# The inverse norms of the queries: into the rotated queries by 0/1 matmuls, instead of into the exponentials' scale

## The chip, the cores and the metric

The kernel runs on all 8 cores of one Trainium2 chip. Each core takes two of the 16 sequences (B = 2, T = 128 tokens, D = 128 features) and does the whole network on them; the cores exchange nothing. The metric is the device time in microseconds (us) of the slowest core. Engines are called as in the profile: PE (TensorE matmul), PEld (its weight load), DVE (VectorE), ACT (ScalarE), POOL (GpSimd), SP (SyncE, which starts the transfers).

## What is computed

The network has four stages with residuals: a cross attention with a state-space convolution ("x0"), a mixture of 8 experts, a second cross attention ("x1"), and six layers of a local-attention transformer, in which more than half of the time is spent. The change sits in the last stage, whose attention is, per layer, cut to what matters:

```python
def l2norm(t):
    return t / jnp.maximum(jnp.linalg.norm(t, axis=-1, keepdims=True), 1e-12)
def attn_layer(x, Wqkv, qs, ksc, Wo):          # 16 heads of 64
    q, k, v = split heads of (x @ Wqkv)
    q = l2norm(q) * qs
    k = l2norm(k) * ksc
    q = q * cos * scale + rotate_half(q) * sin * scale
    k = k * cos * inv + rotate_half(k) * sin * inv
    out = local_attention(q, k, v)              # windows of 32, softmax(8 q k + mask) v
    return out.transpose(0, 2, 1, 3).reshape(b, n, INNER) @ Wo
for i in range(6):
    x = attn_layer(shift_tokens(x), ...) + x
    x = ffn_layer(shift_tokens(x), ...) + x     # layernorm, W1, a * gelu(gate), W2
```

The inverse norm of a query row is one number per token and head. It may be multiplied into the query before the scores, or into the scores afterwards.

## The kernel before, in words

The six layers times two sequences make 12 **units** (UNITS). The two sequences alternate, so that unit n+1 (the other sequence) can be prepared while unit n is in its softmax and feed-forward part. Nothing schedules at run time: each engine executes a list of steps that is written out by hand, one loop per engine (`for h in range(2, UNITS + 3)`, with `new`, `mid`, `old`, `late` for units h to h-3), and waits on semaphores (`done[...]`) for what other engines make. An engine that waits holds up everything behind it in its own list. Setup, x0, the experts and x1 stand ahead of the loop as a straight list of calls per engine.

One unit goes through these steps (line numbers are the profile's):

- `rows_of` (PE L1036) makes query and key rows into the PSUM tile pC, in four pieces qB, qA, kB, kA of 128x512; two banks hold them, so a piece waits until its bank's last reader is done. `squared` (ACT L1290) squares each piece, `multiplied` (DVE L1606, 128x1024) multiplies it with the rotary tables, `turned` (POOL L639) adds the two halves of the rotation.
- `squares_summed` (PE L1052) sums the squares per head, `norms_inverted` (DVE L1613 to L1622) makes the inverse square roots rnT by Newton steps.
- Keys: `key_norms_spread` (PE L1061) copies each inverse norm over its head's rows by a matmul with a 0/1 matrix, `keys_normed` (DVE L1640, 128x1024) multiplies it in.
- Queries: `query_norms_turned` (PE L1068) transposes rnT, and `query_norms_out` (DVE L1632) copies the inverse norms into rq, one column per head, with the tokens on the partitions.
- `scores` (PE L991, L997) writes mask and scores of 16 heads into pA and pB, four groups g of four heads. `maxima` (DVE L1669, L1673) takes the row maxima mx of a group and makes nm = -mx * rq. `exps` (ACT L1297) makes, head by head, exp(rq * score + nm), with the sum of the row into psums. `sums_inverted` (DVE L1685), `probs` (POOL L644) divide by the sums.
- `probs_turned` (PE L1074) with its copies (ACT L1305), `values` (PE L1043, two pieces v1 and v0, copies ACT L1259), `outputs` (PE L1088), `attended_out` (ACT L1311), `projected` (PE L1095).
- Feed-forward: `attended` (DVE L1692), `shifted` (PE L1101, L1102), `moments_out` and `root_of_variance` (DVE L1697 to L1702, POOL L657), `normed` (DVE L1646), `normed_turned` (PE L1117), `normed_out` (DVE L1653), `next_residual` (PE L1110, L1111), `gate_up` and `linear_up` (PE L972, L979), `gelus` (ACT L1271), `gated` (DVE L1663), `down_turned` and `down` (PE L1014, L1022), and the next unit's xsT (ACT L1282).

```python
dve.tensor_reduce(mx[:, in_group(g)], chunks(group(g)), AX.X, ALU.max)
dve.scalar_tensor_tensor(nm[:, in_group(g)], mx[:, in_group(g)], -1.0, rq[:, n % 2, in_group(g)], ALU.mult, ALU.mult)
for h in range(4 * g, 4 * g + 4):
    act.activation(prob[:, h, :], group(g)[:, ...], ACT.Exp, bias=nm[:, h:h + 1], scale=rq[:, n % 2, h:h + 1], accum_out=psums[:, h:h + 1])
```

Of the kernel before, what the change touches and what calls it, by code (L numbers as in the profile page):

```python
# [24 lines left out]
ALU = mybir.AluOpType  # L25
ACT = mybir.ActivationFunctionType
AX = mybir.AxisListType
# [4 lines left out]
T = 128  # L32
# [59 lines left out]
N_SETUP, N_FIRST, N_CONST = 3, 5, 9  # L92
# [85 lines left out]
def flamingo(nc, a, out):  # L178

    with ExitStack() as ctx:  # L180
# [39 lines left out]
        key_heads = sb("key_heads_sb", [128, 4, 128])  # L220
        LC = sb("LC", [128, DEPTH, L_ALL])
# [121 lines left out]
        def blocks(p):  # L343
# [14 lines left out]
        rq = sb("rq", [T, 2, NH])  # L358
        mx = sb("mx", [T, NH])
# [23 lines left out]
                "v1": pC[:, 1, :], "kr": pC[:, 0, :], "qr": pC[:, 1, 0:T], "O0": pD[:, 0, :], "O1": pD[:, 1, :], "y": pD[:, 0, 0:D], "sh": pD[:, 0, D:2 * D],  # L383
# [101 lines left out]
        def _(sp):  # L485
# [16 lines left out]
            sp.dma_start(key_heads[:], a["key_heads"].rearrange("p (c m) -> p c m", c=4)).then_inc(ldc, 16)  # L502
            sp.dma_start(LC[:], a["l1_cols"].rearrange("p (l c) -> p l c", l=DEPTH)).then_inc(ldc, 16)
# [19 lines left out]
        def _(pool):  # L523
# [156 lines left out]
            f0_affine(1)  # L680
            f0_out_root(1)
            f0_out_affine(1)
            route_root(1)
            context_spread(0)
            x1_root(0)
            context_spread(1)
            layer_tables(0, 0)
            x1_probs(0)
            layer_tables(0, 1)
            layer_tables(1, 0)  # L690
            x1_root(1)
            x1_out_root(0)
            turned(0, 0, 0)
            turned(0, 0, 1)
            x1_probs(1)
            layer_tables(1, 1)
            turned(0, 1, 0)
            turned(0, 1, 1)
            later_tables(0)
            x1_out_root(1)  # L700
            probs(0, 1)
            probs(0, 2)
            probs(0, 0)
            turned(1, 0, 1)
            probs(0, 3)
            turned(1, 1, 0)
            attended_kept(0)
            later_tables(1)
            root_of_variance(0)
            turned(1, 1, 1)  # L710
            turned(1, 0, 0)

            for h in range(2, UNITS + 3):
                new, mid, old, late = h, h - 1, h - 2, h - 3
                if mid < UNITS:
                    probs(mid, 1)
                if new < UNITS:
                    turned(new, 0, 1)
                if mid < UNITS:
                    probs(mid, 2)  # L720
                    probs(mid, 0)
                if new < UNITS:
                    turned(new, 0, 0)
                if mid < UNITS:
                    probs(mid, 3)
                if new < UNITS:
                    turned(new, 1, 1)
                if mid < UNITS:
                    attended_kept(mid)
                    root_of_variance(mid)  # L730
                if new < UNITS:
                    turned(new, 1, 0)
# [4 lines left out]
        def _(pe):  # L737
# [244 lines left out]
            def scores(n):  # L982
# [4 lines left out]
                pe.wait_ge(done["qaddA"], n + 1)  # L987
                pe.wait_ge(done["qaddB"], n + 1)
# [12 lines left out]
            def next_turned(n):  # L1001

                pe.wait_ge(V5e.sem, V5e.at("xn", n))
                pe.wait_ge(done["rq"], n)
# [99 lines left out]
            def next_residual(n):  # L1104

                pe.wait_ge(done["xab"], n + 1)
                if n + B < UNITS:
                    pe.wait_ge(done["rq"], n + B)
# [9 lines left out]

            x0_values(0)
            x0_turned(0)  # L1120
            x0_keys(0)
            x0_values_film(0)
            x0_values(1)
            x0_values_film(1)
            x0_queries(0)
            x0_scores(0)
            x0_turned(1)
            x0_keys(1)
            kernel_rows()
            x0_queries(1)  # L1130
# [17 lines left out]
            context(0)  # L1148
# [5 lines left out]
            expert_down(0, 0)  # L1154
            route_bias(0)
            expert_up(0, 3)
            expert_down(0, 1)
            f0_down(1)
            expert_up(0, 4)
            expert_down(0, 2)  # L1160
            expert_up(0, 5)
            expert_down(0, 3)
            expert_up(0, 6)
            expert_down(0, 4)
            expert_up(0, 7)
            route_turned(1)
# [1190 lines left out]
```

## Time and profile before

| | |
|---|---|
| median of 3 runs | 474.62 us (473.65 to 475.89) |
| time of the profiled execution | 475.43 us |
| span of its slowest core (core 2) | 473.5 us; the cores' spans go from 467.9 us |
| busy share of that span | PE 76%, DVE 62%, ACT 58%, POOL 38% |

The profile page is of one execution, on its slowest core; the time of a run holds the span and some 2 us around it. In the trace an operation has a start, a length and, where its engine stood idle ahead of it, the idle time with what ended it. The chain of waits follows back from the last instruction to what released it, so its pieces add up to the span; a busy engine that isn't in the chain costs nothing at that place.

### The profile page before, as it was taken

The page shows a single profiled execution, that of the slowest core. Times are in us where ns is not written, and L with a number is a line of the kernel's source. Part 1 is how long each engine was busy: PE and PEld are TensorE (multiplying, and loading weights), DVE is VectorE, ACT ScalarE, POOL GpSimd, SP SyncE. Part 2 cuts the span into 40 slices and gives each one's busy share as a digit, 9 for nine tenths or more (in the row PEclk, how much of TensorE's full clock was granted, in tenths as well). Part 3 has the DMA queues.
Part 4 walks back from the last instruction along what each step waited for, and adds up shares of the span by engine and source line. Part 5 has one row for each costly group of instructions (what it writes and reads, how often), then busy time and mean ns, then how long its engine had stood idle before and what let it go on. Part 6 is the DMA issues. An engine that isn't in the chain of part 4 may idle for free.

```text
span 473.5 us, 10304 instructions; the slowest of 8 cores (467.9 to 473.5 us)
## 1 busy us (share of the span) xinstructions
PE 360.0 (76%) x3692; PEld 290.0 (61%) x3704; DVE 294.6 (62%) x792; ACT 276.6 (58%) x809; POOL 182.1 (38%) x191
## 2 busy tenths in 40 slices
PE   0161934698987869889897979797989898888584
PEld 0021823398874658667676767676767677676473
DVE  0879676535365766575757576767676667676502
ACT  4942100266563348494949595858585867767652
POOL 0128101314342725463636354454534252515220
PEclk9999999999898798999999999999999999999955
DMA  6995000000006000000600041003200230000000
GB/s 125 291 325 214 5 1 0 0 1 3 2 0 228 0 2 1 2 1 1 226 6 1 1 171 61 1 1 112 119 1 1 70 161 1 0 2 3 0 1 11
DMA packets 4165, 25.53 MB, mean 54 GB/s; under 512 B 939, under 2 KB 2196, under 8 KB 3092
## 3 DMA queue, kind: packets, MB, share of 16 engines
q1 hardware_dynamic: 4116, 24.88, 15.6%
q8 instruction: 30, 0.49, 0.4%
q14 instruction: 19, 0.16, 0.1%
HBM read 24.75 MB, written 0.13 MB: 53 GB/s over the span
## 4 chain that ended last, share of the span: by engine, by line
PE 42%; issue 22%; POOL 14%; DVE 12%; ACT 6%; DMA 2%; SPq 1%; POOLq 0%; DVEq 0%; ACTq 0%
PE pA L997 5%; ACT arena L1297 4%; PE pD L1095 4%; PE pC L1043 4%; POOL arena L644 4%; PE pD L1088 4%; DVE arena L1606 4%; POOL arena L639 3%; PE pD L972 2%; PE pC L1052 2%; PE pD L890 2%; PE pC L1061 2%; PE pD L979 2%; PE pB L900 2%; DVE mx L1669 2%
## 5 line engine op out<-in xcount | busy, mean ns | idle before, releaser
L644 POOL TENSOR_TENSOR arena<-arena,rsum 128x512 f32<-128x512 f32 x48 | 49.5, 1039 | 83.8 <-DVE rsum L1685 83.5
L639 POOL TENSOR_TENSOR arena<-arena 128x512 f32<-128x512 f32 x48 | 60.9, 1270 | 25.5 <-DVE arena L1606 25.5
L1036 PE MATMUL pC<-xsT,WL 128*128 128x128 f32 x384 | 52.9, 287 | 17.8 <-DVE arena L1606 13.0
L1036 PEld LDWEIGHTS pC<-xsT,WL 128*128 128x128 f32 x384 | 46.7, 195 | 24.4 <-issue 20.8
L1606 DVE TENSOR_TENSOR arena<-pC,tables 128x1024 f32<-128x1024 f32 x48 | 56.6, 1219 | 5.8 <-ACT arena L1290 5.8
L1297 ACT ACTIVATE arena<-pA,nm,rq 128x128 f32<-128x128 f32 x96 | 43.0, 474 | 2.4 <-DVE nm L1673 2.4
L1297 ACT ACTIVATE arena<-pB,nm,rq 128x128 f32<-128x128 f32 x96 | 43.4, 493 | 0.0
L1669 DVE TENSOR_REDUCE mx<-pA 128x4 f32<-128x512 f32 x24 | 16.5, 688 | 23.9 <-PE pB L997 23.9
L1259 ACT COPY arena<-pC 128x512 f32<-128x512 f32 x24 | 14.7, 611 | 23.8 <-PE pC L1043 23.8
L1271 ACT ACTIVATE gate<-pD,LC 128x128 f32<-128x128 f32 x36 | 10.6, 365 | 30.6 <-PE pD L972 30.6
L1290 ACT ACTIVATE arena<-pC 128x512 f32<-128x512 f32 x48 | 26.8, 620 | 2.7 <-PE pC L1036 2.7
L997 PEld LDWEIGHTS pA<-arena 32*128 32x128 f32 x384 | 22.4, 186 | 5.1 <-issue 5.1
L1095 PE MATMUL pD<-WL,arena 128*128 128x128 f32 x192 | 25.4, 287 | 0.0
L1088 PE MATMUL pD<-arena 128*64 128x128 f32 x384 | 25.3, 288 | 0.0
L1043 PE MATMUL pC<-WL,xsT 128*128 128x512 f32 x48 | 25.3, 608 | 0.0
L651 POOL TENSOR_TENSOR x_attended_b<-x_attended,B 128x128 f32<-128x128 f32 x12 | 5.5, 454 | 51.3 <-DVE x_attended L1692 51.3
L997 PE MATMUL pA<-arena 32*128 32x128 f32 x384 | 24.6, 276 | 0.0
L997 PE MATMUL pB<-arena 32*128 32x128 f32 x384 | 24.6, 276 | 0.0
L1095 PEld LDWEIGHTS pD<-WL,arena 128*128 128x128 f32 x192 | 23.1, 197 | 2.2 <-ACT arena L1311 1.9
L1452 ACT ACTIVATE arena<-pD,CO 128x128 f32<-128x128 f32 x64 | 18.1, 368 | 10.7 <-PE pD L890 6.2
L1074 PE MATMUL pB<-ident_sb,arena 128*128 128x128 f32 x96 | 17.1, 304 | 9.3 <-POOL arena L644 9.3
L1088 PEld LDWEIGHTS pD<-arena 128*64 128x64 f32 x384 | 22.3, 144 | 2.2 <-issue 2.2
(323 smaller groups left out, 931.9 us busy)
## 6 DMA issues: line engine op xcount, KB each, us to landing
WL<-w_l SPq DMA_DIRECT2D x6, 2624.0 KB, 11.4
arena<-mw SPq DMA_DIRECT2D x1, 2048.0 KB, 17.9
WL<-mw SPq DMA_DIRECT2D x1, 2048.0 KB, 23.7
W<-w SPq DMA_DIRECT2D x1, 972.0 KB
R<-r SPq DMA_DIRECT2D x1, 840.0 KB, 11.8
W<-w SPq DMA_DIRECT2D x1, 568.0 KB, 13.3
rope_sb<-rope SPq DMA_DIRECT2D x1, 384.0 KB
B<-l_b SPq DMA_DIRECT2D x1, 384.0 KB
```

Source lines behind the costliest of these rows:

```text
L639: pool.tensor_tensor(r[:, 4 * x + 1 + half, :], r[:, 4 * x + 1 + half, :], r[:, 4 * x + 3 * (1 - half), :], ALU.add).then_inc(done[f"{name ...
L644: pool.tensor_tensor(prob[:, 4 * g:4 * g + 4, :], prob[:, 4 * g:4 * g + 4, :], rsum[:, in_group(g)].unsqueeze(2).to_broadcast([T, 4, T]), ...
L997: ins = pe.matmul(group(g)[:, 128 * c:128 * c + 128], r[at, 1 + half, c, :], r[at, 5 + half, c, :], start=False, stop=(c == 3 and half == ...
L1036: ins = pe.matmul(bank[name][:, 128 * c:128 * c + 128], weight(n, W_QKV + x * INNER + 512 * half + 128 * c, 128), xsT[:], start=True, stop ...
L1043: pe.matmul(bank[f"v{j}"], xsT[:], weight(n, W_QKV + 2 * INNER + 512 * j, 512), start=True, stop=True).then_inc(done[f"v{j}"], 1)
L1088: ins = pe.matmul(bank[f"O{j}"][o:o + E, at:at + T], v[:, n % 2, E * h:E * h + E], probT[:, h, :], start=True, stop=True)
L1095: ins = pe.matmul(bank["y"], oT[:, c, :], weight(n, W_O + D * c, D), start=(c == 0), stop=(c == 7))
L1290: act.activation(sq[:, 2 * x + half, :], bank[name[0] + name[1]], ACT.Square).then_inc(done[name[0] + "sq" + name[1]], 1)
L1297: ins = act.activation(prob[:, h, :], group(g)[:, 128 * (h % 4):128 * (h % 4) + 128], ACT.Exp, bias=nm[:, h:h + 1], scale=rq[:, n % 2, h:h ...
L1452: ins = act.activation(gT[e % 2][:, c, :], pD[:, e % 2, 128 * c:128 * c + 128], ACT.Gelu, bias=co("mb1", 4 * e + c))
L1606: dve.tensor_tensor(out_, src, tab, ALU.mult).then_inc(done[f"{name}m{b}"], 1)
L1669: dve.tensor_reduce(mx[:, in_group(g)], chunks(group(g)), AX.X, ALU.max).then_inc(dve_own.sem, dve_own.step("done"))
```

## The change

The queries are treated as the keys are. Four matmuls with a new 0/1 matrix `query_heads` (`query_norms_spread`) copy the inverse norms of the queries over their heads' rows, in place of the transpose, and a product of 128x1024 on DVE (`queries_normed`, done["qn"]) multiplies them into the rotated queries, in place of the small copy to rq. The scores then wait for qn, the exponentials take no scale, and one reduction with a negation writes nm, in place of the reduction to mx and the product with rq. The new constant is loaded beside the others. The lists of all engines are written in another order, also those of setup, experts and x1.

```diff
-            def query_norms_turned(n):
+            def query_norms_spread(n):
                 pe.wait_ge(done["newt"], n + 1)
                 pe.wait_ge(done["vo1"], n + 1)
-                pe.transpose(bank["qr"], rnT[:], ident[:]).then_inc(done["qr"], 1)
+                for c in range(4):
+                    ins = pe.matmul(bank["qr"][:, 128 * c:128 * c + 128], query_heads[:, c, :], rnT[:], start=True, stop=True)
+                ins.then_inc(done["qr"], 1)
...
-            def query_norms_out(n):
+            def queries_normed(n):
                 dve.wait_ge(done["qr"], n + 1)
-                dve.wait_ge(done["e3"], max(n - 1, 0))
-                dve.wait_ge(done["neg3"], max(n - 1, 0))
-                dve.tensor_copy(rq[:, n % 2, :].rearrange("p (g c) -> p g c", c=4), bank["qr"].rearrange("p (c r) -> p r c", r=32)[:, 0:4, :]).then_inc(done["rq"], 1)
+                dve.wait_ge(done["qaddA"], n + 1)
+                dve.wait_ge(done["qaddB"], n + 1)
+                q = turns_of[n % 2][:, 1:3, :]
+                dve.tensor_tensor(q, q, bank["qr"].unsqueeze(1).to_broadcast([128, 2, 4 * T]), ALU.mult).then_inc(done["qn"], 1)
...
-                    ins = act.activation(prob[:, h, :], group(g)[:, 128 * (h % 4):128 * (h % 4) + 128], ACT.Exp, bias=nm[:, h:h + 1], scale=rq[:, n % 2, h:h + 1],
+                    ins = act.activation(prob[:, h, :], group(g)[:, 128 * (h % 4):128 * (h % 4) + 128], ACT.Exp, bias=nm[:, h:h + 1],
                                          accum_out=psums[:, h:h + 1])
...
                 dve.wait_ge(done["S"], n + 1)
-                dve.tensor_reduce(mx[:, in_group(g)], chunks(group(g)), AX.X, ALU.max).then_inc(dve_own.sem, dve_own.step("done"))
-                dve.wait_ge(dve_own.sem, dve_own.turn)
-                dve.wait_ge(done["rq"], n + 1)
                 dve.wait_ge(done[f"e{g}"], n)
-                dve.scalar_tensor_tensor(nm[:, in_group(g)], mx[:, in_group(g)], -1.0, rq[:, n % 2, in_group(g)], ALU.mult, ALU.mult).then_inc(done[f"neg{g}"], 1)
+                dve.tensor_reduce(nm[:, in_group(g)], chunks(group(g)), AX.X, ALU.max, negate=True).then_inc(done[f"neg{g}"], 1)
...
             x0_centre(0)
             inverse_of_a()
-            x0_keys_spread(0)
             numerators()
             input_factors()
+            x0_keys_spread(0)
             row_factors()
+            row_cosines()
             x0_in(1)
-            row_cosines()
...
             expert_acc(0, 4)
             route_centre(1)
-            route_top(1)
             expert_acc(0, 5)
             expert_acc(0, 6)
-            route_weights(1)
+            route_top(1)
             expert_acc(0, 7)
```

The last two pieces of the diff are of DVE's list, in the setup and in the experts. Three places show how the lists move.

**PE, a unit of the loop, from the projection of one unit to the gate of its feed-forward part.** Line 1043 is the values, 1061 and 1068 the spreads (before, 1068 is the transpose), 1101/1102 the shift, 1117 the transpose of the normed rows. Before:

```order
L1095 MATMUL pD<-WL,arena 128x128 x8
L1101 MATMUL pD<-x_attended,shift_sb 128x64
L1102 MATMUL pD<-x_attended,ident_sb 128x64
L1043 MATMUL pC<-WL,xsT 128x512
L1061 MATMUL pC<-rnT,key_heads_sb 128x128 x4
L1068 MATMUL pC<-ident_sb,rnT 128x128
L1117 MATMUL pD<-ident_sb,xn 128x128
L1110 MATMUL pC<-ident_sb,x_attended_b 64x128
L1111 MATMUL pC<-shift_sb,x_attended_b 64x128
L972 MATMUL pD<-xnT,WL 128x128 x3
```

and after, where the values stand at 1042, the spreads at 1068 and 1060:

```order
L1096 MATMUL pD<-WL,arena 128x128 x8
L1042 MATMUL pC<-WL,xsT 128x512
L1102 MATMUL pD<-x_attended,shift_sb 128x64
L1103 MATMUL pD<-x_attended,ident_sb 128x64
L1042 MATMUL pC<-WL,xsT 128x512
L1068 MATMUL pC<-rnT,query_heads_sb 128x128 x4
L1060 MATMUL pC<-rnT,key_heads_sb 128x128 x4
L1118 MATMUL pD<-ident_sb,xn 128x128
L1111 MATMUL pC<-ident_sb,x_attended_b 64x128
L1112 MATMUL pC<-shift_sb,x_attended_b 64x128
L972 MATMUL pD<-xnT,WL 128x128 x3
```

Between projection and gate there are now both pieces of the values (before, v0 stood between the transposes of the probabilities and the sums of squares, far ahead of the projection) and eight instead of five instructions of spreading.

**ACT, a unit of the loop, from the next rows' copy to the copies of the turned probabilities.** Line 1297 (1298 after) is the exponentials, pB holding groups 2 and 3, pA groups 1 and 0; 1290 (1291) is the squares of the next unit. Before:

```order
L1282 COPY xsT<-pC 128x128
L1297 ACTIVATE arena,psums<-pA,nm,rq 128x128 x4
L1290 ACTIVATE arena<-pC 128x512 x2
L1297 ACTIVATE arena,psums<-pB,nm,rq 128x128 x4
L1297 ACTIVATE arena,psums<-pA,nm,rq 128x128 x4
L1290 ACTIVATE arena<-pC 128x512 x2
L1297 ACTIVATE arena,psums<-pB,nm,rq 128x128 x4
```

and after:

```order
L1283 COPY xsT<-pC 128x128
L1298 ACTIVATE arena,psums<-pB,nm 128x128 x4
L1291 ACTIVATE arena<-pC 128x512
L1298 ACTIVATE arena,psums<-pA,nm 128x128 x4
L1291 ACTIVATE arena<-pC 128x512
L1298 ACTIVATE arena,psums<-pA,nm 128x128 x4
L1291 ACTIVATE arena<-pC 128x512
L1298 ACTIVATE arena,psums<-pB,nm 128x128 x4
L1291 ACTIVATE arena<-pC 128x512
```

The exponentials read no rq, and one square of the next unit follows each group, in place of two after every second of them.

**PE, from x1's last softmax to the first unit's scores.** Line 1036 (1035 after) is unit 0's query and key rows, 948 x1's transposed probabilities of sequence 1, 958 and 965 (the same in both) its outputs and its projection. Before:

```order
L1036 MATMUL pC<-xsT,WL 128x128 x16
L948 MATMUL pD<-ident_sb,tables 77x128 x8
L948 MATMUL pA<-ident_sb,tables 77x128 x8
L1052 MATMUL pC<-arena,heads_sum_sb 32x128 x16
L958 MATMUL pB<-arena 32x128 x16
L1043 MATMUL pC<-WL,xsT 128x512
L965 MATMUL pB<-W,arena 128x128
L1043 MATMUL pC<-WL,xsT 128x512
L1061 MATMUL pC<-rnT,key_heads_sb 128x128 x4
L1068 MATMUL pC<-ident_sb,rnT 128x128
L991 MATMUL pA<-band_sb,identb_sb 128x512 x2
```

and after:

```order
L948 MATMUL pA<-ident_sb,tables 77x128 x8
L948 MATMUL pD<-ident_sb,tables 77x128 x8
L958 MATMUL pB<-arena 32x128 x16
L965 MATMUL pB<-W,arena 128x128
L1035 MATMUL pC<-xsT,WL 128x128 x16
L1051 MATMUL pC<-arena,heads_sum_sb 32x128 x16
L1042 MATMUL pC<-WL,xsT 128x512 x2
L1068 MATMUL pC<-rnT,query_heads_sb 128x128 x4
L1060 MATMUL pC<-rnT,key_heads_sb 128x128 x4
L990 MATMUL pA<-band_sb,identb_sb 128x512 x2
```

Unit 0's rows stood ahead of x1's transposed probabilities of sequence 1, and stand behind its projection now. ACT's and DVE's lists move in the same way: unit 0's squares and its rotary products come after x1's last copy and last residual sum.

## Rows read from the trace of the kernel before

**Rows 1.** Timeline of PE: the mask matmul that opens the scores, units 0 and 11.

```profile
170.64 0.38 PE L991 MATMUL pA<-band_sb,identb_sb 128*128 128x512 bf16 x1 [1.50 <-DVE arena L1640]
...
441.18 0.38 PE L991 MATMUL pA<-band_sb,identb_sb 128*128 128x512 bf16 x1
```

**Rows 2.** Chain of waits, one period of the loop: start us, us, what.

```profile
337.76 0.02 issue
...
338.13 0.43 PE pD L1101 x2
...
339.70 0.89 PE pC L1061 x8
...
340.77 0.23 PE pD L1117
...
346.01 0.02 issue
...
355.26 0.66 PE pA L1074 x4
355.92 0.86 PE pC L1043 x2
...
362.26 0.02 issue
```

**Rows 3.** Timeline of ACT in the same period: start us, us, what, xcount.

```profile
342.48 0.89 ACT L1271 ACTIVATE gate<-pD,LC 128x128 f32<-128x128 f32 x3 [2.15 <-PE pD L972]
...
346.82 0.27 ACT L1282 COPY xsT<-pC 128x128 f32<-128x128 f32 x1 [1.95 <-PE pC L1015]
346.99 0.46 ACT L1297 ACTIVATE arena<-pA,nm,rq 128x128 f32<-128x128 f32 x1
347.34 0.20 ACT L1297 ACTIVATION_READ_ACCUMULATOR arena<-pA,nm,rq 128x1 f32 x1
...
348.74 1.10 ACT L1290 ACTIVATE arena<-pC 128x512 f32<-128x512 f32 x2
```

**Rows 4.** Groups by line: one 128x1024 product and one gelu, mean ns.

```profile
L1640 DVE TENSOR_TENSOR arena<-arena,pC 128x1024 f32<-128x1024 f32 x12 | 14.7, 1222 | 1.6 <-PE pC L1061 1.1
...
L1271 ACT ACTIVATE gate<-pD,LC 128x128 f32<-128x128 f32 x36 | 10.6, 365 | 30.6 <-PE pD L972 30.6
```

**Rows 5.** Timeline of DVE and POOL in the same period.

```profile
349.44 2.36 DVE L1606 TENSOR_TENSOR arena<-pC,tables 128x1024 f32<-128x1024 f32 x2 [0.37 <-ACT arena L1290]
...
351.94 1.27 POOL L639 TENSOR_TENSOR arena<-arena 128x512 f32<-128x512 f32 x1 [1.74 <-DVE arena L1606]
...
353.17 2.04 POOL L644 TENSOR_TENSOR arena<-arena,rsum 128x512 f32<-128x512 f32 x2
```

**Rows 6.** Timeline from x1's last softmax to unit 0's scores.

```profile
151.00 2.02 PE L1036 MATMUL pC<-xsT,WL 128*128 128x128 f32 x16 [0.46 <-ACT xsT L1282]
...
153.67 1.28 ACT L1478 ACT_TABLE_LOAD   x1
...
154.66 3.04 PE L1036 MATMUL pC<-xsT,WL 128*128 128x128 f32 x16 [1.64 <-DVE arena L1606]
...
163.79 0.29 DVE L1613 TENSOR_SCALAR ss<-pC 128x128 f32<-128x128 f32 x1 [1.51 <-PE pC L1052]
...
166.72 0.49 PE L965 MATMUL pB<-W,arena 128*128 128x128 f32 x2 [0.84 <-ACT arena L1489]
166.99 0.29 DVE L1622 SCALAR_TENSOR_TENSOR rnT<-rh,rnT 128x128 f32<-128x128 f32 x1
```

**Rows 7.** Windows: busy time of PE, PEld, DVE, ACT, POOL, then PE's clock.

```profile
155.00:160.00 5.00, 3.76 (x21) 3.31 (x20) 4.35 (x6) 2.28 (x3) 4.28 (x4) 0.59 0.00 0
```

**Rows 8.** Timeline of the setup: POOL's wait for `x0_in(1)`.

```profile
32.37 1.46 POOL L169 TENSOR_TENSOR N<-N,minus_half 128x1 f32<-128x1 f32 x1 [17.31 <-DVE N L162]
```

**Rows 9.** Timeline of the experts: two up-projections that waited for DVE.

```profile
116.51 1.13 PE L900 MATMUL pB<-WL,arena 128*128 128x128 f32 x8 [1.16 <-DVE XD L2022]
118.17 1.85 PE L900 MATMUL pB<-WL,arena 128*128 128x128 f32 x8 [0.54 <-DVE XD L2022]
```

More of the change, by code:

```diff
@@ L715, in _ @@
                 if mid < UNITS:
+                    probs(mid, 2)
                     probs(mid, 1)
+                if new < UNITS:
+                    turned(new, 0, 0)
+                if mid < UNITS:
+                    probs(mid, 0)
+                    probs(mid, 3)
                 if new < UNITS:
@@ L1154, in _ @@
             expert_down(0, 0)
+            context(0)
             route_bias(0)
@@ L1214, in _ @@
                 if 0 <= late < UNITS:
+                    probs_turned(late, 3)
+                    outputs(late, 0)
+                    outputs(late, 1)
+                    projected(late, 0)
+                    projected(late, 1)
+                if old < UNITS:
+                    values(old, 1)
+                if 0 <= late < UNITS:
                     shifted(late)
                 if old < UNITS:
-                    values(old, 1)
+                    values(old, 0)
+                    query_norms_spread(old)
                     key_norms_spread(old)
-                    query_norms_turned(old)
                 if 0 <= late < UNITS:
@@ L1566, in _ @@
                 if old < UNITS:
-                    exps(old, 1)
-                if mid < UNITS:
-                    squared(mid, 0, 0)
-                    squared(mid, 0, 1)
+                    x_out_turned(old)
+                if 0 <= late < UNITS:
+                    exps(late, 2)
                 if old < UNITS:
-                    exps(old, 2)
-                    exps(old, 0)
-                if mid < UNITS:
-                    squared(mid, 1, 0)
-                    squared(mid, 1, 1)
@@ new lines, in _ @@
+                if old < UNITS:
+                    squared(old, 0, 0)
+                if 0 <= late < UNITS:
+                    exps(late, 0)
+                if old < UNITS:
+                    squared(old, 1, 1)
+                if 0 <= late < UNITS:
+                    exps(late, 3)
+                if old < UNITS:
+                    squared(old, 1, 0)
+                if 0 <= late < UNITS:
+                    probs_turned_out(late, 1)
+                    probs_turned_out(late, 0)
+                    probs_turned_out(late, 2)
+                    probs_turned_out(late, 3)
+                    attended_out(late, 0)
+                    attended_out(late, 1)
@@ L1588, in _ @@
+                if old < UNITS:
+                    values_out(old, 1)
+                    values_out(old, 0)
+                if 0 <= late < UNITS:
+                    gelus(late)
+                if old < UNITS:
                     gelu_table(old)
                 if mid < UNITS:
-                    values_out(mid, 1)
-                if old < UNITS:
-                    gelus(old)
-                    exp_table(old)
+                    exp_table(mid)
         @block.vector
@@ L2266, in constants @@
             spread[c, 4 + i, c, i] = 1
+            spread_q[c, i, c, i] = 1
     return {
         "ident": np.eye(128, dtype=np.float32),
-        "heads_sum": sums.reshape(128, 64), "key_heads": spread.reshape(128, 512),
+        "heads_sum": sums.reshape(128, 64), "key_heads": spread.reshape(128, 512), "query_heads": spread_q.reshape(128, 512),
         "band": band,
```

259 lines of the change are left out of this document (110 added, 149 removed), and 2 rows, old and new, of the table done.

## The prediction

> **What bounds the kernel now.** I read the page first, then the starts of the scores in the timeline, the chain of waits over one period, the timelines of ACT, DVE and POOL in that period, and at last the places ahead of the loop where the lists move. PE is the busiest engine, with 76% of the span. The mask matmul of unit 0 starts at 170.64 us and that of unit 11 at 441.18 [rows 1]: eleven periods take 270.54 us, 24.6 each, so a tenth in the period is worth 1.1 us. Both the loop and the straight part of 170 us ahead of it count.
>
> In the chain of waits a period falls into two halves [rows 2]. **Half A**, from the end of the projection (337.76) to the end of the scores (346.01), is 8.25 us and is PE's own work almost throughout. **Half B**, from there to the end of the next projection (362.26), is 16.25 us: it begins with maxima, exponentials and squares on ACT, goes through DVE's rotary products and POOL's turning and dividing, and ends with PE from the transposes of group 0 (355.26) on. The two are 24.50 us, so they stand for the mean well. The profiled execution took 475.43 us, 0.8 over the median of 474.62; the sum is made against it, and 0.8 is taken off at the end.
>
> **Half A.** Before, the transpose of the normed rows ends 3.24 us after the projection (340.77 + 0.23 - 337.76). Now PE has on this way: v1 0.86 (the price of v0 in [rows 2]), the shift 0.43, v0 0.86, the queries' spread 0.89 (it has the keys' shape), the keys' spread 0.89, the transpose 0.23: 4.16. The old transpose of the inverse norms, and the wait of 0.37 ahead of the shift that v1 now fills, are gone. That is 0.92 later. The query product, 1.22 [rows 4], can start when its spread ends at 3.05 and ends at about 4.35; the residual's matmuls wait for it, since its bank is theirs, and start some 0.05 behind the 4.16 they would otherwise have had. The copy of the turned rows has to queue behind the same product on DVE. The keys' product of 1.22 follows that copy and ends at about 5.8, when PE is still in the gate matmuls: it lies beside them, and if it didn't, up to 1.2 would be added. All else in the half stays: **+0.98**.
>
> **Half B, the exponentials.** Four exponentials with their four reads of the accumulator go from 346.99 to 348.74 [rows 3], 0.44 each. From one exponential's start to its read are 0.35 (346.99 to 347.34), from the read to the next some 0.09. No row shows an exponential without a scale pointer and with an accumulator. The nearest is gelu, the same tile size with a bias pointer alone: three take 0.89 [rows 3] with 365 ns for one [rows 4], so one starts 0.26 after the other. One bound of the saving is nothing (what makes the exponential longer might be the accumulation). The other is a step of 0.26, with the read hidden as well. I take the gelu's 0.26 plus the 0.09 of the read, a step of 0.355, since gelu is the nearest row and differs in just these two things: 0.083 saved on each. The page "ScalarE: Activation LUTs" of the Trainium skill (section "What ACT_TABLE_LOAD costs") gives about 93 ns for each pointer operand of this kind. By it the 104 exponentials counted below would save some 1 us more in all than by the rows.
>
> The product with rq that goes from the maxima saves nothing: the first exponential has to come behind the copy of the next rows, which starts at 346.82 [rows 3], and that waits for PE, not for the maxima. The later groups' maxima lie beside exponentials.
>
> With the new order I count from the scores' end (0). Exponentials of group 2 from 0.98 to 2.40; square qB to 2.90 (squares follow at 0.5, half of 1.0 between 348.74 and the next exponential); group 1 to 4.32; square qA, 0.6, to 4.92; its rotary product, 1.22, to about 6.25 with the hand-over; POOL's turn 1.27 [rows 5] to 7.65; then the dividing of group 0, 1.02 (2.04 for two [rows 5]), to 8.67; the transposes of group 0 start at 8.72. Before they started 9.25 after the scores. The bank order holds: kB's product ends near 8.2, so the sums of squares, which write its bank, don't wait. From there to the end of the projection were 7.00 (355.26 to 362.26) with v0 in it; v0 has moved to half A, so 6.14. Half B becomes 14.86: **-1.39**.
>
> **The loop.** +0.98 - 1.39 = -0.41 per period. Eleven periods at 24.51 - 0.41 = 24.10 take 265.1 against 270.54: **-5.4**. Behind the last scores stand 16 more exponentials, at 0.083: **-1.3**.
>
> **The first unit.** Here is the other side. Before, unit 0's query and key rows ran at 151.00 and 154.66 [rows 6], beside x1's last softmax, and its inverse norms were ready at 167.28, with x1's last projection ending at 167.21; the scores opened 3.4 later, at 170.64. Now all of unit 0 comes behind that projection. The projection itself comes earlier: the table load of 1.28 [rows 6] is done ahead of time, the values don't stand before it (its wait of 0.84 for ACT goes), but its transposes start with POOL's half, the later one. I get an end near 165.6. Then, in series: rows qB 1.0, a square 0.6, four rotary products of 1.18 (2.36 for two [rows 5]) with gaps for the banks 5.4, the inverse norms 3.5 (163.79 to 167.28 [rows 6]), the queries' spread 0.9, two products 2.44, hand-overs 0.2: 14.0. The scores open at 179.6: **+9.0**, with 8 to 10 for the gaps.
>
> In this stretch PE does little. In 155 to 160, with PE busy for 3.76 of 5 us, the granted clock was 0.59 [rows 7], near the lower of its levels (1.2 of 2.4 GHz), and 16 row matmuls took 3.04 instead of 2.02 [rows 6]. Of what PE has in the series above (1.0 + 0.9 and the outputs of x1) I add **+0.4**; nothing is the lower bound, 3 the upper, all of it at half the clock.
>
> **Setup.** `row_cosines`, two products of 128x1024 at 1.22 [rows 4], now stands ahead of `x0_in(1)` on DVE, for which POOL had waited 17.31 at 32.37 [rows 8]. In full that is **+2.4**, and nothing if the x0 stage ends on other work. POOL waits for just that, and what follows on POOL is later work of the setup, so I take the full value. **Experts.** The routing's top and weights move behind two accumulations that PE waited for: 1.16 and 0.54 of waits, and a pass of 1.85 instead of 1.13 [rows 9], 2.4 at most. One of x1's roots now stands behind a context step on POOL, which takes some back: half, **-1.2**, with 0 to -2.4. The new constant is one transfer more, needed only 150 us later: nothing, and if it were late the first scores would wait for it.
>
> **The sum**: -5.4 - 1.3 + 9.0 + 0.4 + 2.4 - 1.2 = +3.9. That is 479.3 for the profiled execution, **478.5 us** against the median, 0.8% slower. A measurement of this kernel tells some 0.5% from no change, 2.4 us: "same" is 472.2 to 477.0.
>
> **The rivals.**
> - **The pointer costs nothing** (the change doesn't do what it says at its main place): the exponential's extra length over gelu comes from the accumulation. Then half B ends 0.66 later, the period is 24.76, eleven make 272.4, the end gains nothing: +8.6, 487.1 us. For it: gelu has no accumulator, so the rows can't part the two. Against: the read is an instruction of its own.
> - **The other side, faster: the step falls to 0.26 to 0.27**, the read hidden too. Eight exponentials a period are in the chain and 16 at the end, 104 in all: 0.01 of the step is worth 1.04 us. From 0.355 to 0.27 it gives 8.8, so 469.7 us. It decides once the step is under 0.295. For it: reads overlap the exponential that follows them (0.20 long, but 0.09 from start to start). Against: that overlap is already in the 0.44.
> - **The front is cheaper**: the two products of the setup are hidden and the experts gain all of 2.4: 3.6 less, 474.9 us, no change. For it: the setup's end has several chains side by side. Against: POOL's 17.31 of waiting.
> - **The first unit at the lower clock**: +2.6, 481.1 us, by [rows 7].
>
> **How the numbers follow.** The forecast has a chance of 0.49, with 475 to 482 as its own range (half a tenth of the period, the setup's and the first unit's bounds); 0.33 of it are slower by over 0.5%, 0.16 within. The free pointer has 0.12 and the lower clock 0.07, both slower. The short step has 0.18, faster. The cheap front has 0.14, of which 0.11 same and 0.03 faster. So faster 0.21, same 0.27, slower 0.52. The range reaches to the two far cases, 469.5 to 487.5; it leaves out about half of the short step's and of the free pointer's chances and little else.
>
> **What would show it.** The period between mask matmuls: 24.1 (24.8 with a free pointer, 23.4 with a short step). The step of the exponentials: 0.355. Half A 9.2, half B 14.9. Unit 0's scores about 10 to 11 us later than 170.64, with the rotary products in a row behind x1's last projection. The prediction is wrong if the period doesn't fall, if the first scores open before 176, or if the keys' product ends after the gate matmuls and the scores wait for it.

## The result and the profile after

The changed kernel took 482.82 us (median of 4 runs, 482.45 to 483.41), against 475.25 us for the kernel before in 4 runs beside it: a ratio of 1.0155, with a 95% interval of 1.0106 to 1.0204. It is slower, as forecast (478.5 us, +0.8%), but by about twice as much. The profiled execution took 482.47 us with a span of 479.5 us, 6.0 more than the span before; the sum had foreseen 3.9. The rest of the 7.0 between the two profiled times lies outside the spans. Medians and ratios below are of fast executions: three of the kernels had one more, of 507, 518 and 515 us, in which one die ran slower, and it is left out.

The first view is the timeline of PE in the changed kernel, the mask matmul that opens the scores of units 0, 1 and 11; it answers to [rows 1].

```profile
183.71 0.63 PE L990 MATMUL pA<-band_sb,identb_sb 128*128 128x512 bf16 x1 [1.85 <-DVE arena L1640]
...
208.76 0.38 PE L990 MATMUL pA<-band_sb,identb_sb 128*128 128x512 bf16 x1
...
450.61 0.38 PE L990 MATMUL pA<-band_sb,identb_sb 128*128 128x512 bf16 x1
```

The first scores open 13.07 us later than before (183.71 against 170.64). The eleven periods then take 266.90 us against 270.54, 3.6 less, and what follows the last mask matmul takes 28.9 us against 32.3, 3.4 less. These three make up the 6.0. The loop did get faster; the loss lies ahead of it.

This compares the slowest core of one execution with the slowest of another, core 2 before and core 0 after. In the mean of all eight cores the span grew by 7.7 (469.85 to 477.56), which is nearer to the 7.6 between the medians; where the two views differ, both are given.

One period, in the chain of waits of the changed kernel (start us, us, what), answers to [rows 2]:

```profile
345.49 1.98 PE pD L1096 x16
347.47 0.86 PE pC L1042 x2
...
348.72 0.91 PE pC L1042 x2
349.64 0.89 PE pC L1068 x8
350.53 1.00 PE pC L1060 x8
351.53 0.11 PE pD L1118
...
356.72 0.25 PE pC L1013
...
365.54 0.66 PE pA L1075 x4
...
369.69 1.98 PE pD L1096 x16
371.67 0.86 PE pC L1042 x2
```

Half A, from the end of the projection (347.47) to the end of the scores (356.72), is 9.25 us; both values, both spreads and the transpose of the normed rows stand in it one behind the other, 4.17 in all. Half B goes from 356.72 to 371.67, 14.95 us. The period is 24.20.

The exponentials, in the timeline of ACT in the same period, answer to [rows 3]:

```profile
357.58 0.27 ACT L1283 COPY xsT<-pC 128x128 f32<-128x128 f32 x1 [1.87 <-PE pC L1014]
357.74 0.37 ACT L1298 ACTIVATE arena<-pB,nm 128x128 f32<-128x128 f32 x1
358.00 0.20 ACT L1298 ACTIVATION_READ_ACCUMULATOR arena<-pB,nm 128x1 f32 x1
358.10 0.37 ACT L1298 ACTIVATE arena<-pB,nm 128x128 f32<-128x128 f32 x1
```

From one exponential to the next are 0.344 us (the mean of this core's groups of four; 0.36 in the rows shown) instead of 0.436: 0.26 to the read, as between gelus, and 0.09 from the read on, as before. The first exponential starts 0.16 behind the start of the copy of the next rows, just as before; the product that left the maxima saved nothing there.

The stretch ahead of the first scores, in the timeline of the changed kernel, answers to [rows 6]. L937 is x1's last scores, L948 its transposed probabilities, L958 its outputs, L965 its projection:

```profile
146.82 2.59 PE L937 MATMUL pD<-tables,arena 128*128 128x385 f32 x4
...
157.61 1.99 PE L948 MATMUL pA<-ident_sb,tables 128*77 128x128 f32 x8 [3.98 <-POOL tables L628]
...
162.66 1.93 PE L958 MATMUL pB<-arena 77*32 77x128 f32 x32 [1.36 <-issue]
...
164.97 0.80 PE L965 MATMUL pB<-W,arena 128*128 128x128 f32 x2 [0.38 <-ACT arena L1490]
165.56 3.62 PE L1035 MATMUL pC<-xsT,WL 128*128 128x128 f32 x16
...
178.77 1.38 PE L1068 MATMUL pC<-rnT,query_heads_sb 128*128 128x128 f32 x8 [2.06 <-DVE rnT L1621]
...
179.95 1.91 PE L1060 MATMUL pC<-rnT,key_heads_sb 128*128 128x128 f32 x8
```

And the windows of that stretch, whose seventh column is PE's granted clock, answer to [rows 7]:

```profile
150.00:155.00 5.00, 0.70 (x4) 0.29 (x4) 3.92 (x8) 1.23 (x1) 0.00 (x0) 0.72 0.00 0
155.00:160.00 5.00, 2.39 (x11) 2.40 (x12) 1.41 (x3) 0.37 (x1) 3.64 (x3) 0.50 0.00 0
160.00:165.00 5.00, 3.27 (x40) 2.46 (x38) 1.22 (x1) 0.99 (x3) 0.00 (x0) 0.50 0.00 0
165.00:170.00 5.00, 4.61 (x22) 4.35 (x23) 1.96 (x4) 1.28 (x3) 0.00 (x0) 0.57 0.00 0
...
180.00:185.00 5.00, 3.15 (x12) 2.00 (x12) 2.70 (x3) 0.34 (x2) 3.01 (x3) 0.50 0.01 2
```

Nothing of unit 0 is left to fill PE's waits. It stands idle from 149.4 to 152.9 and again from 153.6 to 157.6, and from 155 to 165 its granted clock is 0.50, the lower level of 1.2 GHz, and 0.57 from 165 to 170. It is up from 170 to 180 (1.00 and 0.96) and at 0.50 again from 180 to 185. x1's outputs take 1.93 us (1.08 in the kernel before), its projection 0.80 (0.49, [rows 6]), unit 0's first rows 3.62 (2.02, [rows 6]), the keys' spread 1.91 (1.05). x1's transposes, at 1.99, ran no faster in the kernel before. From x1's last scores to unit 0's first were 20.5 us before (150.18 to 170.64) and are 34.3 now (149.41 to 183.71). Ahead of that the changed kernel is 0.8 us earlier on these two cores, and 0.8 later in the mean of all eight (149.5 against 148.7).

The other cores of that execution show what the clock does with the same lists. On cores 5 and 6 it was 0.79 and 0.74 from 160 to 165 and 1.00 from then on; the outputs took 1.08 there and the projection 0.49, and the first scores opened 30.8 and 31.0 us after x1's last, against 33.5 to 34.3 on the other six.

### The profile page after: what moved, and what is told of

It is laid out like the page before. It is cut to its first block, busy times and chain, and to the rows that moved or that the text cites. A ratio compares the mean times of both kernels' runs of the same rounds, so it can differ in the third digit from the quotient of the medians.

```text
span 479.5 us, 10414 instructions; the slowest of 8 cores (474.5 to 479.5 us)
## 1 busy us (share of the span) xinstructions
PE 364.1 (76%) x3776; PEld 296.9 (62%) x3788; DVE 293.7 (61%) x744; ACT 262.4 (55%) x810; POOL 180.6 (38%) x191
## 4 chain that ended last, share of the span: by engine, by line
PE 54%; issue 17%; POOL 10%; DVE 9%; ACT 7%; DMA 2%; SPq 1%; POOLq 0%; DVEq 0%; ACTq 0%
PE pA L996 5%; PE pD L1096 5%; PE pD L1089 4%; PE pC L1042 4%; ACT arena L1298 4%; DVE arena L1605 3%; POOL arena L639 3%; PE pC L1035 3%; POOL arena L644 3%; PE pC L1060 3%; PE pD L890 3%; PE pC L1051 3%; PE pB L900 2%; PE pC L1068 2%; PE pD L972 2%
## 5 line engine op out<-in xcount | busy, mean ns | idle before, releaser
L644 POOL TENSOR_TENSOR arena<-arena,rsum 128x512 f32<-128x512 f32 x48 | 49.5, 1042 | 96.7 <-DVE rsum L1682 96.7
L1605 DVE TENSOR_TENSOR arena<-pC,tables 128x1024 f32<-128x1024 f32 x48 | 58.8, 1224 | 20.7 <-ACT arena L1291 20.5
L1298 ACT ACTIVATE arena<-pB,nm 128x128 f32<-128x128 f32 x96 | 35.0, 413 | 2.1 <-DVE nm L1670 2.0
L1298 ACT ACTIVATE arena<-pA,nm 128x128 f32<-128x128 f32 x96 | 34.3, 394 | 0.0
L1291 ACT ACTIVATE arena<-pC 128x512 f32<-128x512 f32 x48 | 30.7, 640 | 6.3 <-PE pC L1035 5.6
L1670 DVE TENSOR_REDUCE nm<-pB 128x4 f32<-128x512 f32 x24 | 16.5, 686 | 26.7 <-PE pB L996 26.7
L1298 ACT ACTIVATION_READ_ACCUMULATOR arena<-pB,nm 128x1 f32 x96 | 24.2, 252 | 0.0
## 6 DMA issues: line engine op xcount, KB each, us to landing
W<-w SPq DMA_DIRECT2D x1, 568.0 KB, 12.5
```

Source lines behind the costliest of these rows:

```text
L644: pool.tensor_tensor(prob[:, 4 * g:4 * g + 4, :], prob[:, 4 * g:4 * g + 4, :], rsum[:, in_group(g)].unsqueeze(2).to_broadcast([T, 4, T]), ...
L1291: act.activation(sq[:, 2 * x + half, :], bank[name[0] + name[1]], ACT.Square).then_inc(done[name[0] + "sq" + name[1]], 1)
L1298: ins = act.activation(prob[:, h, :], group(g)[:, 128 * (h % 4):128 * (h % 4) + 128], ACT.Exp, bias=nm[:, h:h + 1], accum_out=psums[:, h:h ...
L1605: dve.tensor_tensor(out_, src, tab, ALU.mult).then_inc(done[f"{name}m{b}"], 1)
L1670: dve.tensor_reduce(nm[:, in_group(g)], chunks(group(g)), AX.X, ALU.max, negate=True).then_inc(done[f"neg{g}"], 1)
```

## Experiments

Each kernel was compared with the kernel before, run on the same chip.

**The scale pointer put back, with a column of ones.**

```diff
-    act.activation(prob[:, h, :], group(g)[...], ACT.Exp, bias=nm[:, h:h + 1],
+    act.activation(prob[:, h, :], group(g)[...], ACT.Exp, bias=nm[:, h:h + 1], scale=unit_scale[:, 0:1],
```

> The changed kernel with one thing put back: the exponentials read a scale again, from a column that holds 1.0, so that the numbers don't change. Theory: the pointer itself is what made an exponential longer. From start to start it goes from the 0.345 us of the changed kernel back to 0.44; eight lie on the chain in each of 11 periods and 16 behind the last scores, so the period goes from 24.18 to about 24.9 and the time up by 104 x 0.095 = 9.9 us, to about 492.5. Rival: the pointer is free, and the shorter exponentials come from something else (the smaller numbers, the order, the missing product ahead of them): the step stays at 0.345 and the time at 482.8.

Measured: 494.57 us, a ratio of 1.040 [1.035, 1.046]. The timeline of ACT in that run:

```profile
366.69 0.46 ACT L1300 ACTIVATE arena<-pB,nm,unit_scale 128x128 f32<-128x128 f32 x1
367.05 0.20 ACT L1300 ACTIVATION_READ_ACCUMULATOR arena<-pB,nm,unit_scale 128x1 f32 x1
367.14 0.46 ACT L1300 ACTIVATE arena<-pB,nm,unit_scale 128x128 f32<-128x128 f32 x1
```

The step is back at 0.436 in the mean, with the read again 0.36 behind the start. The pointer alone is the whole difference in the step. The period rose by 0.87, to 25.06, where eight exponentials would have given 0.74. In the chain of waits of that run all sixteen exponentials and four squares of a unit lie, up to the sums of squares (375.94), while in the period shown above the chain of the changed kernel leaves ACT for DVE's rotary product behind the first eight: with the longer step the way over ACT becomes the longest. The page "ScalarE: Activation LUTs" of the Trainium skill (section "What ACT_TABLE_LOAD costs") puts such a pointer operand at about 93 ns; these runs agree with it, at 93 (0.436 less 0.344).

**Unit 0 put back beside x1.** Its calls go back to where they stood before in the lists of PE, ACT, DVE and POOL; PE's part:

```diff
             next_turned(0)
-            x1_probs_turned(1, 0)
-            x1_probs_turned(1, 1)
-            x1_outputs(1)
-            x1_projected(1)
             rows_of(0, 0, 1)
             rows_of(0, 0, 0)
             rows_of(0, 1, 1)
             rows_of(0, 1, 0)
+            x1_probs_turned(1, 1)
+            x1_probs_turned(1, 0)
             squares_summed(0)
+            x1_outputs(1)
+            x1_projected(1)
```

> The changed kernel, in which unit 0's query and key rows, squares, rotary products, turns and norms stand again where they stood before, beside x1's last softmax, on all four engines; the loop stays. Theory: the place of unit 0 alone makes the first scores late. They opened 34.3 us after x1's last scores in the changed kernel and 20.5 before; now about 21.5 (one more product and a longer spread than before), so they open near 171 instead of 183.7 and the time falls by 12 to 13 us, to about 470. Rival A: x1's end gets slower when it shares its engines again, and only half comes back: 476. Rival B: the late start is due to the low clock of that stretch, which stays: 479 to 481.

Measured: 466.74 us, 0.983 [0.980, 0.987] of the kernel before, and 16 us less than the changed kernel. PE in that run:

```profile
148.39 2.55 PE L937 MATMUL pD<-tables,arena 128*128 128x385 f32 x4
...
151.76 2.02 PE L1035 MATMUL pC<-xsT,WL 128*128 128x128 f32 x16 [0.46 <-ACT xsT L1283]
...
168.06 1.16 PE L1068 MATMUL pC<-rnT,query_heads_sb 128*128 128x128 f32 x8 [0.22 <-DVE rnT L1626]
...
171.84 0.38 PE L990 MATMUL pA<-band_sb,identb_sb 128*128 128x512 bf16 x1 [1.73 <-DVE arena L1645]
```

From x1's last scores (150.94) to unit 0's are 20.9 us, near the 20.5 of the kernel before although there is one product more. The stretch gave back 13.4 us and the first period 1.3 (23.8 instead of 25.05), while the front was 1.5 later in that execution: the span fell by 13.8. Over four executions of each the slowest span fell by 15.3 in the mean (480.25 to 464.98); the rest of the 16 lies outside the spans. It is more than the 12 to 13 expected, but the theory held: the place of unit 0 made the loss, and both rivals fall, the low clock as a cause by itself among them. How much of the loss the clock carried, this run doesn't tell; a later one does.

**The new products in the old lists, and the old scale in the new lists.** The first is the kernel before with the definitions of the changed one; the second the changed kernel with the definitions of before. The two calls that differ:

```diff
-                    query_norms_turned(old)
+                    query_norms_spread(old)
...
-                    query_norms_out(mid)
+                    queries_normed(mid)
```

> The kernel before, with its own lists, and only the arithmetic changed: the spread of the queries' norms in place of the transpose, the product into the queries in place of the small copy, exponentials without a scale, one negated reduction. Theory: in the old lists the query product stands between the normed rows and their copy on DVE and behind the keys' spread on PE, so it lengthens half A (projection to the end of the scores) by about 1.5 us, more than the 0.76 that eight shorter exponentials give back in half B: a period of about 25.2, +8 over the 475 of before less 1.5 at the end, plus 1.5 in the first unit: about 483. Rival: DVE has room there and PE's extra 0.7 is all that half A loses: the period stays at 24.5 and the time at 475 to 476.

> The changed kernel's lists with the arithmetic of before: transpose and small copy, scale pointer, maxima with the product. Theory: half A loses the spread (0.89 against 0.2) and the wait for the product, about -0.8, half B gets the longer exponentials back, +0.76, and a little for the product behind the maxima: a period of 24.1 to 24.3, the first unit 1.5 to 2 us earlier (no product, a shorter spread), the end 1.5 later: about 482 to 483, so the new lists alone would account for the loss. Rival: the lists are only good with the new arithmetic, the period rises to that of before, 24.5 or more: 486 or more.

Measured: 495.17 us, 1.044 [1.040, 1.049], and 492.66 us, 1.039 [1.034, 1.044]. Both are worse than either parent, and the theory missed in both; in the second its rival, a period of 24.5 or more, was right:

| period of the loop, us | old scale | new products |
|---|---|---|
| old lists | 24.51 | 26.01 |
| new lists | 24.95 | 24.19 |

In the old lists half A grew by 1.8, somewhat more than the 1.5 expected. In the chain of waits of that run the residual's matmuls (L1111) wait 1.25, during which the timeline has DVE in the query product (355.77 to 356.99):

```profile
354.73 1.00 PE pC L1068 x8
...
355.84 1.25 issue
357.10 0.29 PE pC L1111
```

And the shorter exponentials gave half B only 0.3: in the old lists the chain leaves ACT for DVE's products after the first four exponentials, so that four lie on it and not eight. The rest of the loss there is the first period, 29.4 instead of 25.5, and the stretch ahead of it, 2.6 longer. In the new lists, with the old scale, half A stayed at 9.2 although the spread of the queries was gone. Its chain of waits:

```profile
330.35 0.93 PE pC L1043 x2
331.27 0.02 issue
331.30 0.59 ACT arena L1259
331.89 0.14 issue
332.03 1.13 PE pC L1061 x8
```

The keys' spread writes the bank of v0 and has to wait for ACT's copy of it, 0.75. In the changed kernel the queries' spread, on the other bank, runs in just that time. So the 0.89 of the new spread costs the new lists next to nothing, and the lists and the products are worth their gain only together.

**PE kept busy ahead of the first scores.** The changed kernel with 52 matmuls of the identity, into banks that nobody reads then:

```diff
+            filler(pC[:, 0, 0:128], 14)
             next_turned(0)
+            filler(pC[:, 0, 0:128], 16)
             x1_probs_turned(1, 0)
             x1_probs_turned(1, 1)
+            filler(pC[:, 0, 0:128], 5)
             x1_outputs(1)
...
+                    if old == 0:
+                        filler(pD[:, 1, 0:128], 8)
                     query_norms_spread(old)
                     key_norms_spread(old)
+                    if old == 0:
+                        filler(pD[:, 1, 0:128], 9)
```

> The changed kernel with 52 idle matmuls of 128x128 on PE, whose results nobody reads, in the waits between x1's last scores and unit 0's scores (14 and 16 on either side of the transposed rows of unit 0, 5 ahead of x1's outputs, 8 and 9 around the spreads). Theory: in that stretch PE's own work on the path runs at the lower clock (granted 0.50 to 0.57 from 155 to 170, 0.50 from 180 to 185) and takes 3.4 us longer than the same work at the higher one: outputs 0.85, projection 0.3, first rows 0.9, the two spreads 1.3. With PE kept busy the clock stays up, the first scores open 2.5 to 3.5 us earlier, at 180 to 181, and the time is 479 to 480.5. Rival: DVE, ACT and POOL set the stretch and the idle matmuls only get in the way: the first scores stay at 183.7 or come later, 483 to 485.

Measured: 475.46 us, 1.002 [0.999, 1.005]: the net loss is gone, with nothing taken out and 52 matmuls added. Windows of that run, PE's clock in the seventh column, and then PE's timeline:

```profile
155.00:160.00 5.00, 4.54 (x41) 4.35 (x41) 2.49 (x3) 0.33 (x1) 2.84 (x3) 1.00 0.00 0
160.00:165.00 5.00, 4.38 (x62) 3.95 (x61) 1.83 (x3) 1.44 (x3) 0.80 (x1) 1.00 0.00 0
```

```profile
148.06 2.79 PE L937 MATMUL pD<-tables,arena 128*128 128x385 f32 x4
...
162.38 1.08 PE L958 MATMUL pB<-arena 77*32 77x128 f32 x32 [0.24 <-issue]
...
180.16 0.38 PE L995 MATMUL pA<-band_sb,identb_sb 128*128 128x512 bf16 x1 [0.15 <-issue]
```

From x1's last scores (150.85) to unit 0's are 29.3 us instead of 34.3. The lower clock had cost 5.0 here, more than the 3.4 of the single rows: the transposes, which the expectation had not counted, take 1.10 and 1.04 instead of 1.99 and 1.91. In the mean of the eight cores it is 4.0 (33.2 to 29.15). What is left over the 20.5 of before, 8.8, is the series; since the 20.5 holds the transposes at half the clock, at an equal clock it would be more. The first period falls from 25.05 to 23.76 as well; in the changed kernel it was 25.0 to 25.6 on cores 0 to 3 and 23.8 on the other four. Of these 6.3 us the span shows 5.0, since the front was 1.4 later in that execution (150.85 against 149.41); over all executions the slowest span fell by 6.4 in the mean (480.25 to 473.87). The median fell by 7.4, and what of it lies outside the spans isn't explained.

**The old front.** The kernel with unit 0 beside x1, with the straight lists of before for setup, x0, experts and x1 on all engines. Of the moves undone, two in DVE's list:

```diff
-            x0_keys_spread(0)
             row_factors()
-            row_cosines()
             x0_in(1)
+            row_cosines()
...
+            route_top(1)
             expert_acc(0, 5)
             expert_acc(0, 6)
-            route_top(1)
```

> The kernel with unit 0 beside x1 (466.7 us), in which the straight lists of setup, x0, experts and x1 are those of the kernel before on all engines, so that of the new lists only the loop's stays. In the trace of the changed kernel x1's last scores ended 0.8 us earlier than before (149.4 against 150.2), with the setup 0.3 later and the experts 1.1 earlier. Theory by these traces: giving the new front up costs 0.8 us, plus up to 1.5 for the table load ahead of x1's last exponentials: 467.5 to 469. Theory of the prediction (setup 2.4 worse, experts 1.2 better): the old front gains 1.2, 465.5. Rival: no difference that can be measured, 466 to 467.5.

Measured: 467.99 us, 0.988 [0.981, 0.995] of the kernel before, where the kernel with unit 0 beside x1 and the new front had 0.983 [0.980, 0.987]: no difference that can be told. The mean span of all cores over four executions is 463.9 with the old front and 463.8 with the new one. In the two profiled executions the convolution did open earlier with the old front, at 71.2 instead of 72.4 in the mean of the cores.

**Idle matmuls behind the last scores, and also ahead of x1's last transposes**, both on the kernel with unit 0 beside x1:

```diff
+                if old == UNITS - 1:
+                    filler(pC[:, 0, 0:128], 12)
                 if old < UNITS:
                     probs_turned(old, 2)
...
+                if late == UNITS - 1:
+                    filler(pC[:, 0, 0:128], 8)
                 if 0 <= late < UNITS:
                     normed_turned(late)
```

> The kernel with unit 0 beside x1 (466.7 us) and 28 idle matmuls of 128x128 in PE's waits behind the last scores: 12 and 2 around the transposes of group 2, 2 ahead of group 0, 8 ahead of the last normed rows, 4 ahead of the last down-projection. In the changed kernel the last unit's outputs took 3.68 us instead of 1.90 of a unit in the loop, the last two transposes 1.11 instead of 0.66 each, the projection 2.19 instead of 2.0, the down-projection 1.65 instead of 0.94, at a granted clock of 0.50 from 460 to 465. Theory: the clock falls there because PE waits for the exponentials; kept busy, it stays up, and 2 to 3.5 us go: 463 to 464.7. Rival: the idle matmuls run at the lower clock themselves and push the real ones back: 466.7 to 469.

> As the run before, and 8 more idle matmuls ahead of x1's last transposed probabilities, where PE waits 2.0 us and the second transposes then ran at half the clock (1.99 instead of 1.10) and the sums of squares too (1.69 instead of 1.08). Theory: up to 1.3 us more than the filled tail alone gives: 462 to 464. Rival: what ends last there is DVE and POOL, and nothing more is gained.

Measured: 464.73 us, 0.981 [0.976, 0.986], and 463.97 us, 0.980 [0.974, 0.985]. The intervals overlap with that of the kernel they start from, so the times alone don't settle it; the rows do for the tail. The last outputs and the last projection in the changed kernel:

```profile
462.35 3.68 PE L1089 MATMUL pD<-arena 128*64 128x128 f32 x32
...
465.96 2.19 PE L1096 MATMUL pD<-WL,arena 128*128 128x128 f32 x16
```

and with the filled tail, with the window around them:

```profile
447.53 1.97 PE L1094 MATMUL pD<-arena 128*64 128x128 f32 x32
449.43 2.05 PE L1101 MATMUL pD<-WL,arena 128*128 128x128 f32 x16
```

```profile
445.00:450.00 5.00, 3.97 (x48) 3.21 (x47) 0.18 (x1) 3.74 (x10) 1.53 (x2) 1.00 0.01 3
```

From the last mask matmul to the end of the span are 25.8 us (436.05 to 461.87) instead of 28.2 in the kernel with unit 0 beside x1 (437.42 to 465.66): 2.4 as the theory had it. On all eight cores it is 25.6 to 25.8 instead of 28.1 to 28.4. Of the 8 matmuls ahead of x1's transposes nothing can be told. Either version is faster than both kernels of this study.

## Why the prediction was right in its direction and too small

| step | predicted, us | measured, slowest cores, us | measured, mean of eight cores, us |
|---|---|---|---|
| eleven periods | -5.4 | -3.6 | -4.0 |
| behind the last scores | -1.3 | -3.4 | -2.2 |
| unit 0 behind x1, the series | +9.0 | +8.8 | +9.1 |
| the same, its clock | +0.4 | +5.0 | +4.0 |
| setup, to the convolution | +2.4 | +0.3 | +1.1 |
| experts, to the end of x1's last scores | -1.2 | -1.1 | -0.3 |
| sum | +3.9 | +6.0 | +7.7 |

The series and the clock are parted by the run with idle matmuls.

- **The step that failed is the clock of the first unit's stretch.** The prediction saw the row for it, 0.59 in 155 to 160 [rows 7], bounded the cost at nothing and 3, and took 0.4 because of "what PE has in the series". It was 5.0, and 4.0 in the mean of the cores, beyond the upper bound. Taking unit 0's matmuls out of x1's waits didn't only put them behind; it left PE with 0.70 us of work in 150 to 155, and then x1's own outputs and projection ran at half the clock too, ahead of the series, as its transposes had before. The rival "the first unit at the lower clock" was the right mechanism, with 2.6 over the forecast where 3.6 to 4.6 came, and a chance of 0.07.
- **The series itself was sized well**: 9.0 against 8.8, once the clock is taken out by the idle matmuls. That it fits so closely is in part luck, since the stretch before, against which it is taken, had its own share of the lower clock.
- **The pointer**: the step was forecast at 0.355 and is 0.344. The rivals of a free pointer and of a short step both fall; putting the pointer back gave 0.436 again. Half A was forecast at 9.23 (8.25 + 0.98) and is 9.25, half B at 14.86 and is 14.95.
- **The loop** gained 1.8 less: 0.9 because ten periods are 24.19 instead of 24.10, and 0.95 because the first one was 25.05. With PE kept busy, or unit 0 beside x1, that first one is 23.8 on every core, so it belongs to the same loss.
- **Behind the last scores** 1.5 came from 16 shorter exponentials. Most of the other 1.9 is put down to the clock: counted from the last mask matmul, the granted clock was higher (0.87 in 465 to 470, 0.81 in 470 to 475) than before (0.63 in 456 to 461, 0.71 in 461 to 466); the last unit's gate matmuls took 0.91 instead of 1.62, and its projection 2.19 instead of 2.78. Part of it is the choice of cores: core 2 of the kernel before had 32.3, the other seven 30.0 to 30.8, and the mean gain is 2.2. Of that the run with the pointer put back gives up 1.9 (28.5 to 30.5), so by the mean the shorter exponentials explain nearly all.
- **The setup** cost 0.3 on the slowest core, but it was not hidden. POOL's root (L169, the row of [rows 8]) and the wave's turn behind it (L562) lie in the chain of waits of both kernels. Before, the turn is at

```profile
33.84 5.20 POOL arena L562
```

and after, the root and the turn are at

```profile
35.49 0.56 POOL N L169
36.04 4.47 POOL arena L562
```

The root starts 3.1 later (32.37 before, [rows 8]), the turn 2.2, the sums of the state 1.5 (48.18 against 46.71), and the convolution, where PE waits for DVE, 0.3, as these two lines of PE's timeline show, before and after:

```profile
71.20 0.80 PE L824 MATMUL pC<-arena,W 128*128 128x128 f32 x2 [7.33 <-DVE arena L1796]
```

```profile
71.53 0.80 PE L824 MATMUL pC<-arena,W 128*128 128x128 f32 x2 [6.93 <-DVE arena L1793]
```

The 7 us of PE's waiting are no slack, since what PE waits for hangs on POOL's root: the convolution starts 38.8 us behind the root on every core before, and 36.0 on every core after. On the cores of the changed kernel the root starts at 35.3 to 37.4 (32.2 to 32.5 before) and the convolution at 71.3 to 73.5 (71.0 to 71.3 before). So a delay of 2.8 to 5.2 came in and the new lists gave 2.8 back behind it, among it 0.9 at the root and 0.7 at the turn; what gave back the rest wasn't taken apart. The forecast had argued from POOL's wait alone, and neither saw that the delay would be larger nor that the way behind it gets shorter.
- **The experts** have the right size for a reason that doesn't hold. With the old front the waits of 1.16 and 0.54 [rows 9] were there again, on all eight cores, and the stretch was no longer for it (from the convolution to the end of x1's last scores 76.4 us in the mean of the cores, and 77.2 with the new front). What the kernel before had lost was a slow pass (1.85 instead of 1.13, [rows 9]) on two cores of that execution, of which the slowest is one; on the other six it took 1.13. In the mean of the eight the gain is 0.3 and not 1.1.

The clock was priced too low and the loop's gain too high, the setup too high and the gain at the end too low. The two pairs erred in opposite ways and partly cancelled; that the time came within the range is in part luck.

## What to carry to other kernels

When work moves out of another stage's waits, count it twice: once where it now stands in series, and once for the clock of the matmul engine that its absence leaves idle, which also slows the work that didn't move. Before believing the worth of a cheaper instruction, count how many of them lie on the chain in that very order of the lists: the same shorter exponential was worth 0.3 us a period in one order and 0.9 in the other. A long wait is slack only if what it waits for doesn't hang on the thing that is delayed; follow the chain back before taking the wait for room. And a term read on the slowest core of one execution can be that core's accident: look at the others.

## What the runs showed of the hardware

- Idle matmuls pay. 52 of them, 12.5 us of PE's time in its waits, took the changed kernel from 1.0155 to 1.002 of the kernel before; at the granted clock of 0.50 the 32 matmuls of the last outputs took 3.68 us, at 1.00 1.97.
- A scale operand read from a column costs an exponential of 128x128 0.093 us from start to start (0.436 against 0.344), even when all its values are one. From the start of the accumulator's read to the next exponential another 0.09 passes, where gelus without a read follow each other at 0.26.
- DVE's integer shift in the norms took 1.13 us at 174.65 while POOL's turn ran (174.43 to 175.69). In the group by line the mean is 588 ns before and 302 ns after. On the cores of both executions the shift takes 0.23 where POOL's turn ends within that time, and otherwise it ends some 0.08 behind the turn's end (0.64 long with 0.56 of the turn left, 1.03 with 0.95). No run moved the turn away, but the two ends go together.
